# An attention item on one core: both value products, then both scores, the next values' transposes beside them, and three lent PSUM banks

**Profiler page.** One profiled execution on the slowest core, in us unless ns is written; L12 is line 12 of the kernel. 1 busy time (PEld: TensorE's weight loads), 2 busy tenths in 40 slices (PEclk: granted clock), 3 DMA queues, 4 the chain that ended last, 5 costly groups with the idle time before them and its releaser, 6 DMA issues.

```text
span 1406.6 us, 20532 instructions
## 1 busy us (share of the span) xinstructions
PE 1359.1 (97%) x6784; PEld 1099.7 (78%) x6784; DVE 1126.3 (80%) x2038; ACT 877.0 (62%) x2336; POOL 663.4 (47%) x524
## 2 busy tenths in 40 slices
PE   6989799999999999999999999999999999998998
PEld 5777587887887878887888788878887888777887
DVE  6677788888888888888888888888888888885664
ACT  5644666766666666666666676667666676666351
POOL 0013465555655565556555555565555555660000
PEclk9999999999999999999999999999999999999999
DMA  6011122212221223122312222222222222210011
GB/s 231 16 53 31 38 68 68 83 38 68 68 80 39 64 67 83 38 68 68 82 40 65 63 71 58 50 65 76 60 54 68 76 60 53 68 45 1 31 46 46
DMA packets 49577, 85.99 MB, mean 61 GB/s; under 512 B 7616, under 2 KB 8512, under 8 KB 49472
## 3 DMA queue, kind: packets, MB, share of 16 engines
q1 hardware_dynamic: 49472, 84.68, 22.2%
HBM read 38.52 MB, written 4.19 MB: 30 GB/s over the span
## 4 chain that ended last, share of the span: by engine, by line
PE 88%; DVE 7%; ACT 3%; issue 1%; DMA 0%; SPq 0%; DVEq 0%; ACTq 0%
PE ps L383 15%; PE ps L385 15%; PE ps L384 15%; PE ps L483 12%; PE ps L509 12%; PE ps L484 11%; PE ps L523 4%; DVE qT L928 2%; PE ps L516 2%; ACT qT L675 2%; PE ps L492 1%; DVE bn L780 1%; PE ps L389 1%; PE ps L438 1%; DVE x L888 0%
## 5 line engine op out<-in xcount | busy, mean ns | idle before, releaser
L483 PE MATMUL ps<-xT_hi,codes 128*128 128x512 f32 x768 | 328.8, 428 | 10.7 <-DVE vT L928 3.1
L928 DVE SCALAR_TENSOR_TENSOR qT<-ps,qks,qT 128x512 f32<-128x512 f32 x384 | 287.8, 749 | 55.6 <-ACT qT L675 26.7
L484 PE MATMUL ps<-xT_lo,codes 128*128 128x512 f32 x768 | 303.1, 395 | 0.0
L1067 POOL TENSOR_TENSOR qT<-qT,cosq 128x512 f32<-128x512 f32 x128 | 165.7, 1295 | 261.9 <-DMA swap<-qT 221.2
L682 ACT ACTIVATE probs<-ps,nmax 128x128 f32<-128x128 f32 (+1 forms) x512 | 208.3, 423 | 112.2 <-DVE nmax L955 112.2
L383 PE MATMUL ps<-w_hi,oT_hi 128*128 128x512 f32 (+1 forms) x544 | 228.1, 419 | 2.8 <-DVE oT_lo L814 2.8
L483 PEld LDWEIGHTS ps<-xT_hi,codes 128*128 128x128 f32 x768 | 144.9, 189 | 95.1 <-ACT qT L675 35.5
L598 ACT ACTIVATE oT_hi<-ps 128x512 fp32r<-128x512 f32 (+1 forms) x144 | 86.0, 598 | 210.3 <-PE ps L385 173.9
L385 PE MATMUL ps<-w_lo,oT_hi 128*128 128x512 f32 (+1 forms) x544 | 212.7, 391 | 0.0
L384 PE MATMUL ps<-w_hi,oT_lo 128*128 128x512 f32 (+1 forms) x544 | 212.3, 390 | 0.0
L692 ACT ACTIVATE probs<-probs,rinv 128x128 f32<-128x128 f32 (+1 forms) x512 | 194.4, 462 | 9.2 <-DVE rinv L959 9.2
(11 more groups left out here) (97 smaller groups left out, 2424.0 us busy)
## 6 DMA issues: line engine op xcount, KB each, us to landing
swap<-qT SPq DMA_DIRECT2D x256, 128.0 KB, 2.3
raw<-qkv_codes SPq DMA_DIRECT2D x48, 256.0 KB, 3.0
swap<-kT SPq DMA_DIRECT2D x64, 128.0 KB, 2.3
raw<-o_codes SPq DMA_DIRECT2D x32, 256.0 KB, 2.9
scl<-o_scales SPq DMA_DIRECT2D x32, 256.0 KB, 3.3
out<-x SPq DMA_DIRECT2D x8, 512.0 KB, 2.8
x<-x_in SPq DMA_DIRECT2D x1, 2560.0 KB, 13.3
qT<-f_weights SPq DMA_DIRECT2D x8, 256.0 KB, 6.0
```

The source lines that it names most:

```text
L483: pe.matmul(to, codes[:, u, c, :], xT_hi[:, duo, c, :], start=True, stop=False, skip_group_check=True)
L484: pe.matmul(to, codes[:, u, c, :], xT_lo[:, duo, c, :], start=False, stop=True, skip_group_check=True).then_inc(p_done, 1)
L928: dve.scalar_tensor_tensor(out=to, in0=bank_of((n, c)), scalar=scale_of(n, c), in1=to, op0=ALU.mult, op1=ALU.add).then_inc(ev_done, 1)
L1067: pool.tensor_tensor(q, q, cos[:, :].unsqueeze(1).to_broadcast([P, 2, S]), ALU.mult).then_inc(cosm_done, 1)
```

**Starting point.**

- time, median of 3: 1406.54 us (1405.76 to 1410.98)
- profiled execution: 1408.41 us, span 1406.6 us
- busy over the span: TensorE 1359.1 us (97%), VectorE 1126.3 (80%), ScalarE 877.0 (62%), GpSimd 663.4 (47%)
- chain that ended last: TensorE 88%, VectorE 7%, ScalarE 3%
- stretch of 340 to 500 us: TensorE 158.94 busy of 160, VectorE 135.66, ScalarE 105.96, granted clock 1.00
- starts of two 512-column products that follow each other without a wait: 628.24 and 628.47 us
- starts of two items' output projections: 626.91 and 645.18 us
- idle of TensorE in 180 to 1300 us: 6.4 us before the value transposes (30 times), 3.4 before values, 2.8 before the transposes of probabilities

**Task.**

```python
x = x + 0.5 * ffn(layernorm(x))      # base product + top-2 of 28 rank-8 adapters
x = x + attn(layernorm(x))
x = x + 0.5 * ffn(layernorm(x))

def attn(h):                          # 32 heads of 128, 8 key/value heads, causal
    q, k, v = (h @ ((codes - 8.0) * scales) for each of q, k, v)   # scales per 128 rows
    q, k = rope(q), rope(k)
    p = softmax(q @ k.T * 128 ** -0.5 + mask)
    return (p @ v) @ ((o_codes - 8.0) * o_scales)
```

**Modification.** TensorE does values 0 and 1 and then scores 0 and 1. The value transposes of the next job stand between them at the end of an odd item (those of job 0 stay where they were). In each item chunk 3 of unit a goes to bank 4, chunk 3 of unit b to bank 0 and chunk 0 of unit c to bank 1, each with a wait for the bank's last reader, and those that use these banks next wait for the eviction; the ring keeps the other nine chunks. ScalarE does the exponentials of half 1 before chunk 0 of unit a, the third copy of transposed probabilities before chunk 0 of unit c, and copies the transposed values at the end of an odd item. VectorE does two chunks of unit c before the low part of output 0 and the third behind it, and takes the low part of output 1 and of the values behind the second row maximum.

```diff
@@ -70,6 +70,10 @@
 GE, HT, RING = 2, 3, 7
 
 
+Y0, Y1, S0 = 0, 1, 4
+LENT = {(0, DC - 1): S0, (1, DC - 1): Y0, (2, 0): Y1}
+
+
 def bank_plan():
 
 
@@ -85,15 +89,21 @@
             for c, bank in enumerate((RING, GE, HT, RING)):
                 put((n, c), bank)
     ring = itertools.cycle((HT, RING, GE))
-    order = [(n, c) for n in FIRST for c in range(DC)]
+    for n in FIRST:
+        for c in range(DC):
+            put((n, c), next(ring))
     for i in range(ITEMS):
         for k, n in enumerate(units_of(i)):
             if n is not None:
-                order += [(n, c) for c in range(DC)]
-            if k == 0 and i % 2 == 0:
-                order.append((None, i // 2))
-    for x in order:
-        put(x, next(ring))
+                for c in range(DC):
+                    if (k, c) in LENT:
+                        plan[n, c], before[n, c] = LENT[k, c], None
+                    else:
+                        put((n, c), next(ring))
+            if i == k == 0:
+                put((None, 0), next(ring))
+        if i % 2 and i + 1 < ITEMS:
+            put((None, i // 2 + 1), next(ring))
     return plan, before
 
 
@@ -470,7 +480,16 @@
                 pe.wait_ge(xh_done, phase * PAIRS + 1)
                 transposes(xt_first[phase], xh[phase]).then_inc(xt_done, 1)
 
-            def unit(n):
+            def lent_free(n, c, i):
+
+                if BANK[n, c] == S0:
+                    pe.wait_ge(exp_done[0], i + 1)
+                elif i:
+                    pe.wait_ge(acc_done[BANK[n, c]], i)
+                else:
+                    handed(pe, 2 * PAIRS - 2 + BANK[n, c])
+
+            def unit(n, i=None):
 
                 j, u = divmod(n, UNITS)
                 g, duo = divmod(j, DUOS)
@@ -478,6 +497,8 @@
                 if g == 0:
                     handed(pe, 4 * duo + 3)
                 for c in range(DC):
+                    if BANK[n, c] in (Y0, Y1, S0):
+                        lent_free(n, c, i)
                     bank_free(pe, (n, c))
                     to = bank_of((n, c))
                     pe.matmul(to, codes[:, u, c, :], xT_hi[:, duo, c, :], start=True, stop=False, skip_group_check=True)
@@ -512,6 +533,8 @@
 
             def p_transposes(i):
                 pe.wait_ge(norm_done[0], i + 1)
+                if units_of(i)[0] is not None:
+                    pe.wait_ge(ev_done, 3 * units_of(i)[0] + DC - 1)
                 for h in range(REP):
                     mm = pe.transpose(s_ps[:, h * P:(h + 1) * P], probs[:, h * P:(h + 1) * P], ident[:, :])
                 mm.then_inc(pt_done[0], 1)
@@ -526,10 +549,13 @@
             def values(i, t):
                 j, s = divmod(i, 2)
                 pe.wait_ge(vl_done, j + 1)
-                if i:
+                n = units_of(i)[1 + t]
+                if n is None:
                     pe.wait_ge(acc_done[t], i)
+                elif t == 0:
+                    pe.wait_ge(ev_done, 3 * n + DC - 1)
                 else:
-                    handed(pe, 2 * PAIRS - 2 + t)
+                    pe.wait_ge(ev0_done, n + 1)
                 for kc in range(t + 1):
                     k = 0 if t == 0 else 1 + kc
                     pe.wait_ge(ptl_done[k], i + 1)
@@ -553,19 +579,22 @@
                 if i:
                     out_project(i - 1, 0)
                 if a is not None:
-                    unit(a)
-                if i % 2 == 0:
-                    value_transposes(i // 2)
+                    unit(a, i)
+                if i == 0:
+                    value_transposes(0)
                 if i:
                     out_project(i - 1, 1)
                 if b is not None:
-                    unit(b)
+                    unit(b, i)
                 p_transposes(i)
                 if c is not None:
-                    unit(c)
+                    unit(c, i)
                 for t in range(HALVES):
                     values(i, t)
-                    if i + 1 < ITEMS:
+                if i % 2 and i + 1 < ITEMS:
+                    value_transposes(i // 2 + 1)
+                if i + 1 < ITEMS:
+                    for t in range(HALVES):
                         scores(i + 1, t)
 
             pe.wait_ge(first_in, 16 * NDMA_FIRST)
@@ -697,6 +726,10 @@
                 act.wait_ge(pt_done[k], i + 1)
                 split_hi(pT_hi[:, k, :], s_ps[:, k * W:(k + 1) * W], pth_done[k])
 
+            def values_hi(j):
+                act.wait_ge(vt_done, j + 1)
+                split_hi(v_hi[:, :, :].rearrange("p t d -> p (t d)"), bank_of((None, j)), vh_done)
+
             def item(i):
                 a, b, c = units_of(i)
                 last = i + 1 == ITEMS
@@ -704,13 +737,11 @@
                 if i == 0:
                     for t in range(2):
                         hand_on(2 * PAIRS - 2 + t, y_ps[t])
+                exps(i, 1, range(REP))
                 if a is not None:
                     first_chunk(a)
-                exps(i, 1, range(REP))
-                if i % 2 == 0:
-                    j = i // 2
-                    act.wait_ge(vt_done, j + 1)
-                    split_hi(v_hi[:, :, :].rearrange("p t d -> p (t d)"), bank_of((None, j)), vh_done)
+                if i == 0:
+                    values_hi(0)
                 normalise(i, 0, range(REP))
                 normalise(i, 1, range(0, 2))
                 if b is not None:
@@ -724,17 +755,18 @@
                         ready(*piece)
                 if last:
                     root(ROOTS1, 0, 4)
-                p_hi(i, 0)
-                p_hi(i, 1)
+                for k in range(3):
+                    p_hi(i, k)
                 if c is not None:
                     first_chunk(c)
-                p_hi(i, 2)
                 if last:
                     act.wait_ge(nmr_done, ROOTS1 + 1)
                     norm(0, xh[1], 0, xh_done)
                 for t in range(HALVES):
                     act.wait_ge(o_done[t], i + 1)
                     split_hi(oT_hi[:, t, :], y_ps[t], oh_done[t])
+                if i % 2 and not last:
+                    values_hi(i // 2 + 1)
                 for piece in ready_in(i):
                     if piece[0] != "o":
                         ready(*piece)
@@ -916,10 +948,10 @@
                 to = slice(f * W, (f + 1) * W)
                 split_lo(w_lo[:, to], q_flat[:, to], w_hi[:, to], wl_done)
 
-            def chunks(n):
+            def chunks(n, which=range(1, DC)):
 
                 to = features(n)
-                for c in range(1, DC):
+                for c in which:
                     dve.wait_ge(p_done, DC * n + c + 1)
                     if c == 1:
                         dve.wait_ge(ev0_done, n + 1)
@@ -966,29 +998,33 @@
                 dve.wait_ge(oh_done[t], i + 1)
                 split_lo(oT_lo[:, t, :], y_ps[t], oT_hi[:, t, :], ol_done[t])
 
+            def values_lo(j):
+                dve.wait_ge(vh_done, j + 1)
+                split_lo(v_lo[:, :, :].rearrange("p t d -> p (t d)"), bank_of((None, j)),
+                         v_hi[:, :, :].rearrange("p t d -> p (t d)"), vl_done)
+
             def item(i):
                 a, b, c = units_of(i)
                 last = i + 1 == ITEMS
                 row_max(i, 1)
                 inverse(i, 0)
-                if i == 0:
+                if i:
+                    out_lo(i - 1, 1)
+                    if i % 2 == 0:
+                        values_lo(i // 2)
+                    accumulate(i - 1, 0)
+                else:
                     for t in range(2):
                         hand_on(2 * PAIRS - 2 + t, y_ps[t])
+                inverse(i, 1)
                 if a is not None:
                     chunks(a)
-                if i:
-                    accumulate(i - 1, 0)
-                inverse(i, 1)
                 if i == 0:
+                    values_lo(0)
                     for h in range(RAWS, REP):
                         dequant("o", 0, h)
                 for kind, g, k in ready_in(i):
                     dequant(kind, g, k)
-                if i % 2 == 0:
-                    j = i // 2
-                    dve.wait_ge(vh_done, j + 1)
-                    split_lo(v_lo[:, :, :].rearrange("p t d -> p (t d)"), bank_of((None, j)),
-                             v_hi[:, :, :].rearrange("p t d -> p (t d)"), vl_done)
                 if i:
                     accumulate(i - 1, 1)
                 if i in (ITEMS - 3, ITEMS - 2):
@@ -1005,12 +1041,15 @@
                     chunks(b)
                 for k in range(3):
                     p_lo(i, k)
+                if c is not None:
+                    chunks(c, (1, 2))
                 out_lo(i, 0)
                 if c is not None:
-                    chunks(c)
-                if not last:
+                    chunks(c, (3,))
+                if last:
+                    out_lo(i, 1)
+                else:
                     row_max(i + 1, 0)
-                out_lo(i, 1)
 
             for p in range(2):
```

**Effect.** Change in run time: -2.8%.

The changed kernel took 1368.5 us (median of 4, 1368.08 to 1369.37), the kernel before 1406.8 beside it: a ratio of 0.9719, 95% interval 0.9705 to 0.9732. That is 38 us less. The profiled execution took 1368.61 us.

A forecast was written before the change was run, and what follows sets the result against it. TensorE was taken to bound the items; 0.30 + 0.09 + 0.235 = 0.63 us an item, 39 us over 63 items, gives about 1367. With 4 us off for VectorE it predicted 1371 us, range 1361 to 1388.

The forecast's parts named there:

- That only distances between starts could shrink: TensorE, whole kernel: busy 158.94 of 160 us at full granted clock, so only distances between its starts can shrink.
- the forecast's sum: TensorE, each item: 0.30 + 0.09 + 0.235 = 0.63 us saved, 39 us over 63 items.
- The hitch of the ring: Chunk 3 start in each of three units: next product 0.10 us too late; lent banks save 0.30 us an item.
- One exit from plain fp32 work saved by joining the scores: First fp32r product behind plain fp32 takes 0.32 instead of 0.23; scores 0 directly before scores 1 save 0.09 us an item.
- The value transposes, put at 0.47 in every second item and at their place: They start 0.38 us too late and have a 0.09 exit; beside the scores both go, 0.47 in every second item.
- The exit of 0.09 that was counted here: Behind the value transposes: their own exit from plain fp32 work, 0.09 us, goes when they stand beside the scores.
- The 4 us put down for a fuller VectorE: VectorE fuller in a shorter item, probabilities' low parts needed 0.8 us earlier by values 1: 4 us off the gain.
- The slack in front of the probabilities' transposes: Between normalising the probabilities (637.55) and their transposes (637.84): 0.3 us of slack, which should hold.
- a danger of this kind, with 1417 us: TensorE waits for VectorE about 0.8 us an item at both values and unit c: 50 us back; slower given 0.06.

**Why the prediction was right, and which of its terms were not.**

**What the time was lost to.** The main cause of the gain is that TensorE no longer waits for PSUM banks. In the kernel before, three ring banks served four chunks of a unit, so one chunk of each unit started just as the eviction of an earlier one ended: 631.23 behind 631.17. The value transposes waited for a bank of the same ring. With only the three lent banks added, and every engine in its old order, the kernel took 1380.5 us against 1409.4 beside it, 29 us less. With all of the change but the lent banks it took 1439.4, 30 us more. The whole change took 1368.5.

**That only distances between starts could shrink: right.** TensorE showed 158.94 us busy of 160 in the kernel before, and some 13 us of idle time over all items. The distances between starts held 41: from the first to the last scores 1121.6 us became 1080.7, 0.65 us an item, where the forecast's sum had 0.63.

**The hitch of the ring, put at 0.10 a unit: right in kind, too small.** The forecast counted the distance behind the waiting product (0.33 instead of 0.23) and not the one before it. This row of the kernel before gives it, 0.27 to the product at 631.23:

```profile
630.96 0.39 PE L484 MATMUL ps<-xT_lo,codes 128*128 128x512 f32 x1
```

Together they are 0.60 instead of 0.46, so 0.14 a hitch, 0.42 an item instead of 0.30: 26 us instead of 19. Added up over all units of the stretch, the distances inside them (without the few above 0.45 us) fell by 27 us, from 326.7 to 299.3. In the changed kernel both distances are 0.23. The Trainium skill, "TensorE: Matmul & The Clock Gate", section "Step-by-step: what each phase is for", says that the drain of one matmul overlaps the fill of the next while they follow each other directly; no run here shows whether the 0.10 behind a wait comes from that.

**One exit from plain fp32 work saved by joining the scores, put at 0.09 an item: wrong, it is nothing.** With scores 0 put back between the two value products the kernel took 1368.9 us, against 1368.5. The forecast read the long distance behind the first fp32r product (0.32) and not the short one before it (0.03). Together they are 0.35, about the 0.34 that a 128-column plain fp32 product (0.11) and an fp32r product of 512 columns (0.23) take at their plain pace. So the 0.09 is the last plain fp32 product's own time, seen one distance late, and joining two groups only moves it: the eight 128-column scores took 0.81 when an fp32r product followed, and 0.88 when the other scores did.

**The value transposes, put at 0.47 in every second item and at their place: the size near, the reason wrong.** The measured saving is 0.41: they start 0.38 sooner, and some 0.03 goes behind that wait. The exit of 0.09 that was counted here is again no saving, as the four transposes take 0.44 in the changed kernel instead of 0.38. The 0.38 was again a wait for a ring bank, and the row of the kernel before said so: it names VectorE's eviction as what the transposes had waited for. With the lent banks alone, and the transposes at their old place, they started 0.24 behind the product before. Put back at that place in the changed kernel they cost 8 us (1376.7), most of it a bank that ScalarE's new order frees late.

**The 4 us put down for a fuller VectorE: not seen.** The items gave 41 us and the forecast's sum was 39. That the sum is so near is partly luck: the hitches were 7 to 8 us too small, and the exit at the scores (6 us) and the value transposes (2 us) too large, which cancels. The total was better than its parts.

**The slack in front of the probabilities' transposes, said to hold: right, but barely.** It was 0.29 us before and is 0.12 now. What the forecast left out is how much hangs on the other engines' order. With lent banks and TensorE's new order, but ScalarE and VectorE in their old one, the kernel took 1409.2 us, as the kernel before (ratio 1.0006, 0.9996 to 1.0016). There the value transposes, at their new place, waited for VectorE to free a chunk of unit c and started 0.96 us late in every second item (30 us), and the transposes of half 1 of the probabilities cost 0.23 more in every item (14 us). The forecast named a danger of this kind, with 1417 us: TensorE waiting for VectorE at the values and at unit c. It came at another place, and what seems to keep it away is that VectorE takes two chunks of unit c before the low part of output 0; no run moved these two chunks alone.

**How the parts hang together.** Banks without the new order give 29 us, order without the banks costs 30, both give 38. ScalarE's later eviction of unit a's first chunk is free only if no one waits for that bank: without the lent banks chunk 3 started at 610.65, behind an eviction that ended at 610.60, and lost 0.73 us in each item. With that eviction alone (and unit c's) back at its old place, still without lent banks, the kernel took 1415.3: VectorE then idled 2.31 us before its reciprocal and took unit a's chunks late. The last 12 us, from 1380.5 with the banks alone to 1368.5, lie in the items with value transposes. The others already take as long with the banks alone as in the changed kernel (16.9 us). In the trace with the banks alone some 7 us are the probabilities' transposes of half 1 (0.23 in 31 items), and 5 us are seven waits of unit b for the bank of the transposed values. Which single moves of TensorE, ScalarE and VectorE take these waits away was not separated; only the place of the value transposes (8 us) and of the scores (none) was measured for itself.

**What to carry to other kernels.**

When an engine shows 99% busy, read the distances between its starts: a product that waits for a PSUM bank for less than a matmul's length leaves no idle time in the profile, but a distance of 0.60 instead of 0.46 around it. Count both sides of any odd distance: here one side alone made a wait look too small (0.10 for 0.14) and a mere shift look like a cost (0.09 for nothing). Look for banks whose real owner is idle just then before reordering anything. A reordering of one engine must be checked against every bank that its new order frees later, since here the same order gained 12 us with the spare banks and lost 30 without them.

**What the runs showed of the hardware.**

- A product of 512 fp32r columns starts 0.227 us behind the one before at a granted clock of 1.00 (ten distances from 628.85 to 631.12 in the changed kernel). The Trainium skill, "TensorE: Matmul & The Clock Gate", section "Back-to-back issue gap", gives N / 2.4 + 2.5 ns as the gap of single products, an estimate of 216 ns, and about 131 ns for a stream of products with their weight loads at N = 512. The trace, a stream of fp32r products that each load their weights, is near the first and does not bear out the second.
- A product of 512 fp32r columns that had to wait for a bank costs 0.10 us more until the next one starts, in both waits read here: 0.33 behind a wait of 0.04, and 0.34 (610.65 to 610.99) behind one of 0.62.
- Plain fp32 products follow each other at 0.11 us with 128 columns (626.00 to 626.88, eight of them) and at 0.22 with 256 (626.88 to 628.43, seven distances of 0.216 and the last of 0.03). An fp32r product behind them starts after only 0.03, and the one behind it later by what is missing: 0.31 to 0.32 behind 128 columns, 0.42 behind 256 (628.43 to 628.85) instead of 0.23. The sum is the same as without the change of type, to within 0.01 us.
